# Cross-attention and FFN on one core: another order of loads, norms and passes in the opening

### What does this kernel compute?

```python
def _L0_xattn_ref(query, key, value, mask, Wq, bq, Wk, bk, Wv, bv, Wo, bo):
    q = _split_heads(query, Wq, bq)
    k = _split_heads(key, Wk, bk)
    v = _split_heads(value, Wv, bv)
    scores = jnp.einsum('bhqd,bhkd->bhqk', q, k) / jnp.sqrt(jnp.asarray(HEAD_DIM, q.dtype))
    scores = jnp.where(mask == 0, jnp.asarray(NEG_INF, scores.dtype), scores)
    probs = jax.nn.softmax(scores, axis=-1)
    out = jnp.einsum('bhqk,bhkd->bhqd', probs, v)
    ...
    return out @ Wo + bo

def _L0_ffn_ref(x, w1, w2):      # _bitlinear: rows quantised to 8 bits, weights to -1, 0, 1
    h = jax.nn.gelu(_bitlinear(x, w1), approximate=False)
    return _bitlinear(h, w2)

x = x + _L0_xattn_ref(_layernorm(x), ctx_1024, ctx_1024, mask, Wq, bq, Wk, bk, Wv, bv, Wo, bo)
x = x + _L0_ffn_ref(_layernorm(x), w1, w2)
```

### What does the change do?

SyncE issues the query weights and biases right behind the first four tiles of x; the bias is brought in four transfers instead of eight. ScalarE issues the key weights first, then the context of batch 0 in thirds, then the whole context of batch 1. On SyncE the mask of batch 1 comes behind the keys of batch 0, and the third batch's load, w1 and w2 and the rows of wo come later than before. The norms are made in groups of 4 and 12 tiles, the second with a buffer for all tiles in the space of the probabilities. The slots of "open" and "lead" are reordered on TensorE, ScalarE and VectorE. A small activation loads ScalarE's table ahead of its first slot.

```diff
--- before.py
+++ after.py
@@ -134,19 +134,19 @@
 
 
 PE_PASS = passes(
-    "T0 X0 T1 T2 Q0 Q1 K0 F0 K1 K2 X1 Q2 Q3",
-    "M0 M1 T0 M2 T1 X2 M3 T2 Q4 Q5 M4 K0 M5 M6 K1 M7 X3 M8 K2 Q6 Q7 M9 V0 M10 F0 V1 M11 V2 R0",
+    "T0 T1 T2 X0 K0 Q0 Q1 K1 F0 K2",
+    "M0 X1 M1 Q2 Q3 T0 M2 T1 X2 M3 T2 Q4 Q5 M4 K0 X3 M5 K1 Q6 Q7 M6 K2 M7 V0 M8 M9 V1 M10 F0 V2 M11 R0",
     PE_EVEN, PE_ODD, "D0 O0 H0 G0 U0 Y0",
     {"M5": "B0", "M9": "Z0"},
     {"M3": "W0", "M4": "W1"})
 ACT_PASS = passes(
-    "T0 X0 T1 T2 sum kf0 kh0 kf1 kh1 kf2 kh2 X1",
-    "T0 T1 X2 T2 sum kf0 kh0 kf1 kh1 X3 kf2 kh2 V0 V1 V2",
+    "T0 T1 T2 X0 kf0 kh0 sum kf1 kh1 kf2 kh2",
+    "X1 T0 T1 X2 T2 sum kf0 kh0 X3 kf1 kh1 kf2 kh2 V0 V1 V2",
     ACT_EVEN, ACT_ODD, "G0", {"e11": "abs"}, {})
 DVE_PASS = passes(
-    "norm1 Q0 Q1 some F0 bias0 norm2 bias1 bias2 Q2 Q3",
-    "m0 m1 norm3 m2 m3 m4 m5 Q4 Q5 m6 m7 m8 m9 m10 m11 m12 m13 some m14 m15 Q6 Q7 "
-    + " ".join(f"m{n}" for n in range(16, 20)) + " F0 m20 m21 m22 m23 neg R0 bias0 bias1 bias2",
+    "Q0 Q1 some F0 bias0 norm1 bias1 bias2",
+    "m0 m1 Q2 Q3 m2 m3 m4 m5 m6 m7 Q4 Q5 m8 m9 m10 m11 Q6 Q7 m12 m13 some "
+    + " ".join(f"m{n}" for n in range(14, 20)) + " F0 m20 m21 m22 m23 neg R0 bias0 bias1 bias2",
     DVE_EVEN, DVE_ODD, "own D0 O0 rows0 rows1 H0 hid0 hid1 hid2 hid3 U0 Y0",
     {"m11": "B0", "m19": "Z0"},
     {"m7": "W0", "m9": "W1"})
@@ -244,8 +244,8 @@
 
         x_rows = sb("x_rows", [PAIR, NT, D])
         spare = sb("spare", [128, 2 * 4 * (D + PAIR)])
-        xn = spare[0:PAIR, 0:2 * 4 * D].rearrange("p (a r d) -> p a r d", a=2, d=D)
-        xn_stat = sb("xn_stat", [PAIR, 12, 4])
+        xn_stat = sb("xn_stat", [PAIR, 12, NT])
+        warm = sb("warm", [1, 1])
         xnt = spare[:, 2 * 4 * D:].rearrange("p (a n) -> p a n", a=2)
         q_all = sb("q_all", [D, 2, B * SQ])
 
@@ -273,6 +273,8 @@
         probs = sb("probs", [KC, NP, 2, HC])
         early_junk = probs[:].rearrange("p n h c -> p (n h c)").bitcast(BF16)[0:MROWS, 0:NBANK * SEG]\
             .rearrange("p (b k) -> p b k", b=NBANK)
+        xn = probs[:].rearrange("p n h c -> p (n h c)")[0:PAIR, NBANK * SEG:NBANK * SEG + NT * D]\
+            .rearrange("p (t d) -> p t d", d=D)
         max_junk = spare[:].bitcast(BF16)[0:MROWS, 0:NBANK * SEG].rearrange("p (b k) -> p b k", b=NBANK)
         pv_own = sb("pv_own", [128, 2, SQ])
         attn = sb("attn", [128, 2, 2, SQ])
@@ -504,31 +506,38 @@
 
             x_groups = x_v.rearrange("t p d -> p t d")
             sp.dma_start(x_rows[:, 0:4], x_groups[:, 0:4]).then_inc(x_loaded[0], 16)
+            wq_groups = wq.rearrange("k (h g r) -> k g h r", h=2, g=2)
+            bq_groups = bq.rearrange("(h g r) -> h r g", h=2, g=2)
+            for a in range(2):
+                for g in range(2):
+                    sp.dma_start(wq_sb[:, g, :].rearrange("k (h a r) -> k h a r", h=2, a=2)[:, :, a, :],
+                                 wq_groups[:, g]).then_inc(wq_loaded, 16)
+                for h in range(2):
+                    at = SLOT * h + GR * a
+                    sp.dma_start(bq_sb[at:at + GR, :], bq_groups[h], allow_slow_non_contiguous=True).then_inc(wq_loaded, 16)
             sp.wait_ge(mask_edge[0], 2)
             load_mask(0, 0)
             sp.dma_start(x_rows[:, 4:NT], x_groups[:, 4:NT]).then_inc(x_loaded[1], 16)
-            sp.wait_ge(ctx_loaded[0], 16)
-            sp.wait_ge(mask_edge[1], 2)
-            load(batch(0, 1))
-            sp.dma_start(wv_sb[:], wv).then_inc(wv_loaded, 16)
-            sp.dma_start(w1_sb[:], w1.rearrange("(a p) i -> p a i", p=128)).then_inc(ff_loaded, 16)
-            sp.dma_start(w2_sb[:], w2).then_inc(ff_loaded, 16)
-
             for n in range(NSEG):
                 place_keys(batch(0, 0), n)
+            sp.wait_ge(mask_edge[1], 2)
+            load_mask(SQ * SK, 1)
+            sp.dma_start(wv_sb[:], wv).then_inc(wv_loaded, 16)
             sp.dma_start(wo_sb[:], wo).then_inc(wo_loaded, 16)
             sp.dma_start(bv_sb[:], bv.rearrange("(p a) -> p a", a=1)).then_inc(wo_loaded, 16)
             sp.dma_start(bo_sb[:], bo.rearrange("(a d) -> a d", a=1).to_broadcast([PAIR, D])).then_inc(wo_loaded, 16)
+            for n in range(NSEG):
+                place_keys(batch(0, 1), n)
             load(batch(0, 2))
+            place_shift(batch(0, 0))
+            sp.dma_start(w1_sb[:], w1.rearrange("(a p) i -> p a i", p=128)).then_inc(ff_loaded, 16)
+            sp.dma_start(w2_sb[:], w2).then_inc(ff_loaded, 16)
             sp.wait_ge(halves_known, 1)
             for t in range(2):
                 for g in range(4):
                     at = VH * (4 * t + g)
                     row = VT * g + VH * (g % 2)
                     sp.dma_start(wo_rows[row:row + VH, t, :], wo[at:at + VH, :]).then_inc(wo_rows_loaded, 16)
-            for n in range(NSEG):
-                place_keys(batch(0, 1), n)
-            place_shift(batch(0, 0))
             step(batch(0, 0))
             step(batch(0, 1))
             with sp.Fori(1, B // 2 - 2) as i:
@@ -539,7 +548,7 @@
             store(batch(B // 2, 1))
             sp.wait_ge(stored, 16 * NT)
 
-        N_WQ = 12
+        N_WQ = 8
         N_WO = 3
         N_WO_ROWS = 8
 
@@ -663,21 +672,14 @@
         @block.scalar
         def _(act):
 
+            act.dma_start(wk_sb[:], wk).then_inc(wk_loaded, 16)
+            act.dma_start(bk_sb[:], bk.rearrange("(p a) -> p a", a=1)).then_inc(wk_loaded, 16)
             ctx_0 = ctx_flat[0:SK * D].rearrange("(c k d) -> k c d", k=KC, d=D)
             for n in range(NSEG):
                 act.dma_start(ctx_sb[:, 0, 4 * n:4 * n + 4], ctx_0[:, 4 * n:4 * n + 4])\
                     .then_inc((ctx_loaded[0], ctx_second, ctx_third)[n], 16)
-            act.dma_start(wk_sb[:], wk).then_inc(wk_loaded, 16)
-            act.dma_start(bk_sb[:], bk.rearrange("(p a) -> p a", a=1)).then_inc(wk_loaded, 16)
-            wq_groups = wq.rearrange("k (h g r) -> k g h r", h=2, g=2)
-            bq_groups = bq.rearrange("(h g r a) -> h g r a", h=2, g=2, a=1)
-            for g in range(2):
-                for a in range(2):
-                    act.dma_start(wq_sb[:, g, :].rearrange("k (h a r) -> k h a r", h=2, a=2)[:, :, a, :],
-                                 wq_groups[:, g]).then_inc(wq_loaded, 16)
-                    for h in range(2):
-                        at = SLOT * h + GR * a
-                        act.dma_start(bq_sb[at:at + GR, g:g + 1], bq_groups[h, g]).then_inc(wq_loaded, 16)
+            act.dma_start(ctx_sb[:, 1], ctx_flat[SK * D:2 * SK * D].rearrange("(c k d) -> k c d", k=KC, d=D))\
+                .then_inc(ctx_loaded[1], 16)
 
             def sum_mask(bt):
 
@@ -759,6 +761,8 @@
                     elif kind in TAKEN_BY_ACT:
                         take(slot, how, bt)
 
+            act.wait_ge(consts, 1)
+            act.activation(warm[:], ones_f[0:1, 0:1], ACT.Copy)
             act.wait_ge(wk_loaded, 32)
             step(batch(-1, 0), "open")
             step(batch(-1, 1), "lead")
@@ -803,6 +807,7 @@
                     pe.wait_ge(wsum_ready, 2)
                 if kind == "W":
                     pe.wait_ge(wtern_ready, n + 1)
+                    pe.wait_ge(wo_rows_loaded, 16 * N_WO_ROWS)
                 if kind == "V" and n == 0 and how == "lead":
                     pe.wait_ge(wv_loaded, 16)
                 if kind == "K" and n == 0 and how == "open":
@@ -853,7 +858,7 @@
                     mm = pe.transpose(bank[0:NPAIR, 0:MROWS], neg_max[0:MROWS, :], ident[0:MROWS, 0:MROWS])
                 elif kind == "X":
                     for r in range(4):
-                        mm = pe.transpose(bank[:, r * PAIR:(r + 1) * PAIR], xn[:, n % 2, r, :], ident[0:PAIR, 0:PAIR])
+                        mm = pe.transpose(bank[:, r * PAIR:(r + 1) * PAIR], xn[:, 4 * n + r, :], ident[0:PAIR, 0:PAIR])
                 elif kind == "Q":
                     mm = pe.matmul(bank[:, 0:4 * PAIR], wq_sb[:, n % 2], xnt[:, n // 2 % 2, :], start=True, stop=True)
                 elif kind == "Z":
@@ -985,7 +990,6 @@
 
             step(batch(-1, 0), "open")
             step(batch(-1, 1), "lead")
-            pe.wait_ge(wo_rows_loaded, 16 * N_WO_ROWS)
             steps(pe, step)
             step(batch(B // 2, 0), "tail")
 
@@ -1035,14 +1039,16 @@
 
             def norm_group(g):
 
-                dve.wait_ge(x_loaded[min(g, 1)], 16)
-                if g > 1:
-                    dve.wait_ge(xn_copied, g - 1)
-                statistics(chain(group_step, 20 * g), x_rows[:, 4 * g:4 * g + 4, :], xn_stat[:], 4)
-                for r in range(4):
-                    ins = dve.tensor_scalar(xn[:, g % 2, r, :], x_rows[:, 4 * g + r, :], xn_stat[:, 6, r:r + 1],
-                                            xn_stat[:, 11, r:r + 1], ALU.subtract, ALU.mult)
-                ins.then_inc(xn_ready, 1)
+
+                first, tiles = (0, 4) if g == 0 else (4, NT - 4)
+                dve.wait_ge(x_loaded[g], 16)
```

(7 more changed lines are left out.)

### What did one profiled run look like?

How to read it: one execution, slowest core, us unless ns; L and a number is a source line. 1 busy time by engine, 2 the same in 40 slices (tenths; PEclk the granted TensorE clock), 3 DMA queues, 4 the chain that set the end, 5 groups by cost and what they waited for, 6 DMA issues and landing times.

```text
span 912.3 us, 33988 instructions
## 1 busy us (share of the span) xinstructions
PE 841.9 (92%) x11724; PEld 634.5 (70%) x11724; DVE 766.7 (84%) x2599; ACT 701.5 (77%) x1272; POOL 303.7 (33%) x360
## 2 busy tenths in 40 slices
PE   1676989999999999999999999999999999999993
PEld 1335767777777777777777777777777777777772
DVE  4887679888898989888898989888898989888954
ACT  1345768978797888979797888979797888979671
POOL 5512352323433333323433333322433333323300
PEclk9888999999999999999999999999999999999996
DMA  5433223343233333343233333343233323340100
GB/s 134 107 78 87 53 65 94 91 101 90 65 92 81 92 82 97 88 106 86 65 90 80 93 80 97 88 107 86 65 91 80 93 80 97 88 108 23 37 2 6
DMA packets 79000, 74.01 MB, mean 81 GB/s; under 512 B 10250, under 2 KB 75258, under 8 KB 78970
## 3 DMA queue, kind: packets, MB, share of 16 engines
q1 hardware_dynamic: 75695, 72.65, 31.0%
q10 hardware_dynamic: 3275, 0.97, 0.5%
HBM read 47.97 MB, written 0.92 MB: 54 GB/s over the span
## 4 chain that ended last, share of the span: by engine, by line
PE 64%; DVE 18%; issue 10%; ACT 3%; ACTq 2%; DMA 1%; DVEq 1%; SPq 1%; POOL 0%; POOLq 0%
PE ps_p L917 10%; PE ps_v L964 10%; PE ps_p L902 10%; PE ps_p L923 6%; PE ps_p L930 6%; PE ps_p L848 6%; PE ps_p L844 6%; DVE spare L1206 4%; PE ps_p L841 4%; DVE mask_bias L1113 1%; DVE row_stat L1025 1%; DVE row_stat L1026 1%; DVE row_stat L1024 1%; PE ps_p L872 1%; PE ps_p L868 1%
## 5 line engine op out<-in xcount | busy, mean ns | idle before, releaser
L1206 DVE CUSTOM_DVE_ANT_0 spare<-ps_p,mask_bias 120x500 bf16<-120x500 f32 x744 | 467.3, 673 | 49.0 <-PE ps_p L902 38.3
L737 ACT ACTIVATE probs<-ps_p 125x448 f32<-125x448 f32 x768 | 352.5, 559 | 57.1 <-PE ps_p L930 53.1
L621 POOL TENSOR_TENSOR k_lo<-k_full,keys 128x500 fp32r<-128x500 f32 x96 | 127.5, 1328 | 255.6 <-ACT keys L727 238.8
L917 PE MATMUL ps_p<-qry_lo,keys 64*125 64x448 f32 x768 | 162.8, 418 | 7.7 <-DVE seg_max L1206 2.6
L902 PE MATMUL ps_p<-keys,qry_hi 64*120 64x500 f32 x768 | 157.5, 430 | 5.6 <-DVE seg_max L1206 5.4
L964 PE MATMUL ps_v<-probs,vals 125*32 125x112 f32 x6144 | 160.7, 260 | 0.3 <-ACT probs L737 0.3
L964 PEld LDWEIGHTS ps_v<-probs,vals 125*32 125x32 f32 x6144 | 145.2, 110 | 22.4 <-issue 22.1
L923 PEld LDWEIGHTS ps_p<-qry_hi,keys 64*125 64x125 f32 x1536 | 146.0, 184 | 8.5
L930 PE MATMUL ps_p<-own_query,mask_bias 57*125 57x448 f32 x768 | 144.8, 370 | 7.5 <-DMA own_query<-shift 7.5
L923 PE MATMUL ps_p<-qry_hi,keys 64*125 64x224 f32 x1536 | 145.6, 266 | 0.0
L917 PEld LDWEIGHTS ps_p<-qry_lo,keys 64*125 64x125 f32 x768 | 72.5, 182 | 64.9 <-DVE seg_max L1206 33.0
(11 more groups left out here) (127 smaller groups left out, 885.1 us busy)
## 6 DMA issues: line engine op xcount, KB each, us to landing
keys<-k_lo SPq DMA_DIRECT2D x384, 62.5 KB, 2.0
ctx_sb<-in_ctx_dram SPq DMA_DIRECT2D x31, 750.0 KB
mask_sb<-in_mask_Bx1xSxS_ik_dram SPq DMA_DIRECT2D x64, 328.1 KB
own_query<-shift SPq DMA_DIRECT2D x64, 1.8 KB
out_dram<-x_rows SPq DMA_DIRECT2D x16, 56.0 KB, 1.6
ctx_sb<-in_ctx_dram ACTq DMA_DIRECT2D x3, 250.0 KB
x_rows<-in_x_dram SPq DMA_DIRECT2D x1, 672.0 KB, 12.7
w_sb<-in_L_ffn_w_dram SPq DMA_DIRECT2D x2, 256.0 KB, 7.2
```

Of the source, the lines that this page charges most:

```text
L621: pool.tensor_tensor(k_lo[:, (p + n) % 2, :], k_full[:, (p + n) % 2, :], keys[:, p, 0, at].bitcast(F32), ALU.subtract)\
L737: act.activation(probs[:, (c + NG * p) % NP, h], ps_p[0:KC, BANK[how]["S", c, h], 0:HC], ACT.Exp)\
L917: pe.matmul(score_bank(c, h, how), keys[rows, p, 0, at], qry_lo[rows, p, :, :], start=True, stop=False, skip_group_check=True)
L1206: dve.tensor_tensor_reduce(junk, ps_p[0:MROWS, BANK[how][slot], 0:SEG], mask_bias[0:MROWS, p, s * SEG:(s + 1) * SEG].bitcast(F32), 1.0, LO ...
```

### What were the times without the change?

| | |
|---|---|
| median of three runs | 913.84 us (913.83 to 914.48) |
| time of the profiled execution | 913.98 us |
| its span | 912.3 us |
| mean granted TensorE clock | 0.977 |
| TensorE busy (matmuls) | 841.9 us, 92% |
| VectorE busy | 766.7 us, 84% |
| ScalarE busy | 701.5 us, 77% |
| GpSimd busy | 303.7 us, 33% |

### What was expected?

The prediction took the opening, up to TensorE's close of the first scores, to set the time: shift leaving at about 74, close at 75 to 76 us instead of 78.78, 3.3 us gained, so 910.5 us, range 906.0 to 914.0.

### Faster or slower?

New time over old: 1.009, so slower.

The changed kernel takes 923.28 us (median of six runs, 922.38 to 924.38), the kernel before beside it 914.2 us: a ratio of 1.009, 95% interval 1.007 to 1.011. It is slower by 9.1 us. The profiled execution's span is 921.1 us against 912.3, its mean granted clock 0.971 against 0.977.

What follows compares the result with a forecast made beforehand.

Steps and rivals of the forecast that it cites:

- The close of the first scores carries over to the end: After the opening, TensorE is 90% or more busy in unchanged order, so a gain or loss at the close should reach the end.
- The first keys at 16 us: On ScalarE in the opening: second context issued from 14 to 15 us, first keys at 16, VectorE at norm1 about 22.
- Norms of 12 tiles in 14 us: On VectorE in the opening: one group of twelve takes 14 us, putting the first maximum at 37 instead of 42.55 us.
- The maxima of batch 0 about 5 us shorter without norm groups among them: Free of a norm group, they end about 10 us earlier; the shift is made at 59 to 60 instead of 69.52.
- The shift leaves 14.2 us after it is made (6.7 and 7.5): On SyncE: 6.7 us behind batch 1's keys plus 7.5 for the third batch's load, so it leaves at about 74.
- The third context lands near 72 us, with 4 us of work behind it: TensorE needs this late context for its next transposes: landing near 72 us, then about 4 us of work before the close.
- a way to the slower side: Maxima gain only 5 us, the load holds the queue for 8, the close comes 3 us later: 917 us; slower 0.10.

### Why was the prediction wrong?

The forecast was 910.5 us, with the first scores closed at 75 to 76 us; measured were 923.28 and 87.48. The main cause: the change moved the load of the third batch behind the keys of batch 1 on SyncE, so that its context was issued at 71.41 us instead of 43.35 and landed at 83.08. TensorE takes its slots in order, and the transposes of that context stand ahead of the first scores: it sat for 18.5 us, from 64.5 to 83.1, and closed the first scores at 87.48 instead of 78.78 us. The move alone, made in the kernel before, raised the time from 914.78 to 928.07 us; with the move alone undone, the changed kernel took 910.03 us instead of 923.28. The rest of the change is a gain of 4.75 us (914.78 - 910.03), the late load a loss of 13 to 14 (923.28 - 910.03, or 9.1 + 4.75).

Step by step:

- **The close of the first scores carries over to the end.** Right. The close came 8.7 us later and the time 9.1; in seven variants the time followed the close within 1.8 us of the kernel before beside them.
- **The first keys at 16 us.** Wrong: 22.45, against 27.13 before. The term counted the issuing of ScalarE's queue, which did end early (its table load came at 13.05), and not that the last third of the first context landed at 20.81. The x rows on the other queue made it late: with those rows held back it landed at 16.95, with the second context held back at 20.81 still.
- **Norms of 12 tiles in 14 us.** Right: 28.93 to 42.15, 13.2 us, and 13.8 to the first maximum. But by starting at 28.93 and not at 22, they put the first maximum at 42.73 and not at 37, which is no gain over 42.55.
- **The maxima of batch 0 about 5 us shorter without norm groups among them.** Right: from the first maximum to the shift 21.8 us (42.73 to 64.57) instead of 27.0 (42.55 to 69.52). It is the whole gain of the opening, 5.0 us at the shift, where 10 were forecast.
- **The shift leaves 14.2 us after it is made (6.7 and 7.5).** Right in size: 13.7 us (64.57 to 78.23). But it did not set the end. With the shift sent ahead of the load, at 69.73, the kernel still took 924.84 us. The forecast's own sum was also about a microsecond short here: in the kernel before, the shift landed 2.5 us after its issue (76.24 to 78.78), so leaving at 74 would give a close at 76 to 77 and not at 75 to 76.
- **The third context lands near 72 us, with 4 us of work behind it.** Wrong, and this is the step that turned the sign. The work was 4.4 us (83.08 to 87.48), but the landing came 11 us later than forecast: 5 us because the keys ahead of it in the queue were later (issue at 71.41, where the forecast's 60 + 6.7 gives 66.7), and 6 us because the transfer took 11.7 us from issue to landing where the forecast's 66.7 and 72 leave 5 to 6. I had given that term no row of its own. The transfers of the kernel before showed the rate. This is its stretch from 47 to 52 us in 40 slices, with the same context under way (issued at 43.35):

```profile
DMA  1223333333333333333333333333333333333399
GB/s 41 53 90 106 111 111 106 111 111 106 111 111 106 106 106 115 102 111 111 106 111 111 106 111 111 106 111 111 106 106 102 115 102 106 111 106 106 106 298 342
```

At 3 tenths of the engines and mostly 106 to 111 GB/s, the 768,000 bytes of a context take 7 us by themselves.

Why the transfer is slow: while the context moved alone, 3 tenths of the 16 engines were busy, at 96 to 110 GB/s. Its transfer has 125 rows, one for each partition. Cut into transfers of 112 and 13 partitions, with nothing else changed, the late context landed 6.3 us after its issue, with mostly 7 to 9 tenths of the engines busy (masks included), and the changed kernel took 918.12 us instead of 923.28. The Trainium skill, "DMA: Bandwidth & Descriptors", section "Why a DMA increments its semaphore by 16 and not by 1", states that such a transfer is spread over the largest number of engines, up to 16, that divides the slowest dimension of both its sides. By that rule 125 partitions use 5 engines. The trace agrees: 5 of 16 is 0.31, and 3 tenths were busy. From about 78.1 us on the masks moved beside the context; how much of the 11.7 us is theirs was not measured by itself.

The forecast also named a way to the slower side, with 917 us: the maxima gain only 5 us, the load holds the queue for 8, and the close comes 3 us later. The first two came about, nearly: 5.0 us, and 6.8 (71.41 to 78.23), and the shift left 2.0 us later than before. It had the sign and not the cause: with the third context loaded early and only its masks late, the kernel took 914.22 us, 4.2 more than with both early (910.03); the context late as well is the other 9 us of 13.2.

### What carries over to other kernels?

When a load moves back in a queue, find the first slot that reads it on every in-order engine, and put its landing beside the other inputs that this engine waits for; the last to land decides. Here it was the context, and sending the shift 8.5 us earlier gained nothing. Take the length of a transfer from the busy share and rate of the transfers in a stretch where it runs alone, not from its bytes at the best rate seen. A transfer that keeps only 3 tenths of the engines busy can be cut by partitions: 112 and 13 partitions here landed in 6.3 us where 125 took 11.7.

### What did the hardware show that I had not expected?

- The context of 125 partitions ran at about 100 to 110 GB/s with 3 tenths of the engines busy; cut in two, it and the masks behind it ran mostly at 214 to 350 GB/s with mostly 7 to 9 tenths.
- How long SyncE is held by issuing a transfer depends on what still stands in the queue: the same two masks took 6.25 us behind the context in one transfer, 0.81 us behind the context in two, and 1.00 us with no context ahead.
- The shift's two transfers of 1.8 KB landed 2.6 us after their issue with nothing large just ahead of them in the queue, and 5.2 us after it behind 656 KB of masks.
- Two queues did share the transfers: holding 672 KB on SyncE's queue brought 250 KB on ScalarE's from 20.4 to 16.9 us. What stood behind in the same queue took nothing.
- TensorE came back from its idle stretch at the lower level: idle from 64.5 us, it had a granted clock of 0.50, 1.2 GHz, from 70 us until the eight transposes at 83.08, which took 1.93 us at that clock. The same eight took 1.04 us at 63.94, at a granted clock of 1.00, in the kernel with the load early.
